# A graph kernel in six stages: the last stage's first buffers are filled earlier, one split is moved, bounds are held in registers

**Profiler page.** The page is one execution under the profiler, slowest core; times in us unless marked ns, Lnnn a source line. Parts: engine busy times, 40 slices in busy tenths (PEclk is TensorE's granted clock), DMA queues, the critical chain, the costliest instruction groups (busy, mean ns, idle before and its releaser), DMA issues. The chain is left out here.

```text
span 3300.7 us, 69930 instructions
## 1 busy us (share of the span) xinstructions
PE 2891.1 (88%) x16568; PEld 2412.4 (73%) x16568; DVE 2565.6 (78%) x6251; ACT 1798.2 (54%) x4294; POOL 2027.7 (61%) x2092
## 2 busy tenths in 40 slices
PE   6999999944999999999999966888865557999998
PEld 5888888833888888888888856777764555777776
DVE  6888888876777777777777756999984556888887
ACT  3887887851233333333333325777764555777777
POOL 6677677612455555555555555666657776777775
PEclk7999999976999999999999988999996668999999
DMA  7888888830112121212121217999977886777776
GB/s 225 282 285 288 286 283 286 283 110 29 50 61 67 60 67 61 66 60 66 61 65 62 67 43 258 340 341 338 343 280 199 228 224 183 233 232 232 234 231 207
DMA packets 265359, 603.35 MB, mean 183 GB/s; under 512 B 41735, under 2 KB 137625, under 8 KB 265172
## 3 DMA queue, kind: packets, MB, share of 16 engines
q1 hardware_dynamic: 199006, 463.56, 40.8%
q0 software_dynamic: 65856, 139.12, 15.6%
q10 hardware_dynamic: 438, 0.00, 0.0%
HBM read 408.85 MB, written 236.48 MB: 196 GB/s over the span
## 5 line engine op out<-in xcount | busy, mean ns | idle before, releaser
L1183 DVE SCALAR_TENSOR_TENSOR acc<-bank,beta_cols_sb,acc 128x256 f32<-128x256 f32 x1176 | 506.1, 478 | 284.0 <-PE bank L1249 267.3
L1247 PE MATMUL bank<-w_hi,hi 128*128 128x512 f32 x1568 | 615.2, 392 | 12.1 <-POOL lo L1082 12.1
L1249 PE MATMUL bank<-w_hi,lo 128*128 128x512 f32 x1568 | 611.3, 390 | 0.0
L1248 PE MATMUL bank<-w_lo,hi 128*128 128x512 f32 x1568 | 611.0, 390 | 0.0
L1710 POOL DMA_INDIRECT gin_e<-gcn_tab,lidx_e x392 | 410.9, 1048 | 121.2 <-issue 104.9
L1132 ACT ACTIVATE acc<-bank,beta_cols_sb 128x256 f32<-128x256 f32 x392 | 164.8, 474 | 567.1 <-PE bank L1249 556.0
L1738 PE MATMUL bank<-wc,rt_e 128*128 128x256 f32 x1568 | 392.4, 393 | 0.0
L1247 PEld LDWEIGHTS bank<-w_hi,hi 128*128 128x128 f32 x1568 | 295.0, 188 | 72.1 <-issue 12.3
L1249 PEld LDWEIGHTS bank<-w_hi,lo 128*128 128x128 f32 x1568 | 294.8, 188 | 61.7
L1248 PEld LDWEIGHTS bank<-w_lo,hi 128*128 128x128 f32 x1568 | 295.1, 188 | 59.8
L1738 PEld LDWEIGHTS bank<-wc,rt_e 128*128 128x128 f32 x1568 | 282.8, 190 | 75.4 <-issue 44.6
(11 more groups left out here) (261 smaller groups left out, 7612.9 us busy)
## 6 DMA issues: line engine op xcount, KB each, us to landing
node_tab<-nrow SPq DMA_DIRECT2D x98, 520.0 KB, 4.0
rin<-node_tab SPq DMA_DIRECT2D x98, 520.0 KB, 6.7
x_tab<-xo SPq DMA_DIRECT2D x98, 520.0 KB, 5.6
xn<-in_x SPq DMA_DIRECT2D x98, 512.0 KB, 5.2
xin<-in_x SPq DMA_DIRECT2D x98, 512.0 KB, 7.3
x1in<-x_tab SPq DMA_DIRECT2D x98, 512.0 KB
out_x<-xo_e SPq DMA_DIRECT2D x98, 512.0 KB, 2.7
gcn_tab<-trow SPq DMA_DIRECT2D x49, 520.0 KB
```

The source lines that it names most:

```text
L1183: nc.vector.scalar_tensor_tensor(acc[:, t % 2, h, :], bank[n][:, h * D:(h + 1) * D], beta_cols_sb[:, 2 * n + h, bass.ds(u, 1)], acc[:, t % ...
L1247: nc.tensor.matmul(bank[n][:, :], hi[:, s, a, e], w_hi[:, a, w], start=a == 0, stop=False)
L1248: nc.tensor.matmul(bank[n][:, :], hi[:, s, a, e], w_lo[:, a, w], start=False, stop=False)
L1249: last = nc.tensor.matmul(bank[n][:, :], lo[:, s, a, e], w_hi[:, a, w], start=False, stop=a == A - 1)
```

**Old kernel.**

- time, median of 3 runs: 3302.74 us (3302.24 to 3303.91)
- the profiled execution's own time: 3302.45 us
- its span: 3300.7 us
- TensorE busy: 2891.1 us, 88% of the span
- VectorE busy: 2565.6 us, 78%
- GpSimd busy: 2027.7 us, 61%
- ScalarE busy: 1798.2 us, 54%

**Computes.**

```python
# layer 0: attention with 8 heads; a node also has an edge to itself
h = einsum('nf,hfd->hnd', x, W)
e = leaky_relu(a_s[:, src] + a_d[:, dst], 0.2)
alpha = softmax of e over the edges of one target, per head
agg = sum over heads of gate_h * segment_sum(h_h[src] * alpha, dst)
ln = layer norm of (agg + gw @ bias + x);  x = layernorm(x + ln @ Wo.T + bo)
# layer 1: normalised graph convolution with weights w from edge_attr
norm = dinv[row] * ew * dinv[col]
out = segment_sum((x @ Wc)[row] * norm, col) + bc
x = layernorm(x + out)
```

**Patch.** The buffers `dt`, `hi`, `lo` of the product stage are now opened before the softmax stage, and block 0 is loaded and split there. The last stage's buffers are opened before the mask stage, which loads their first four blocks `xin`, copies four sets of indices and fills four `gin`. The bounds of the indirect DMAs are given as a register that is set once per stage.

```diff
 # softmax stage
+                    sp.dma_start(dt[:, 0, :, :]..., diff_t[0:1, :, :]...).then_inc(b_load[0], 16)
                     hold(sp, s_sig, 1, sp_gate)
...
                     link(nc.gpsimd.tensor_tensor(w_lo[:, :, :], w_sb[:, :, :], w_hi[:, :, :].bitcast(FP32), ALU.subtract))
+                    pool.wait_ge(b_hi, 1)
+                    nc.gpsimd.tensor_tensor(lo[:, 0, :, :], dt[:, 0, :, :], hi[:, 0, :, :].bitcast(FP32), ALU.subtract
+                                            ).then_inc(b_lo, 1)
...
                     nc.scalar.activation(w_hi[:, :, :], w_sb[:, :, :], ACT.Copy).then_inc(s_hi, 1)
+                    act.wait_ge(b_load[0], 16)
+                    nc.scalar.activation(hi[:, 0, :, :], dt[:, 0, :, :], ACT.Copy).then_inc(b_hi, 1)
 # product stage: load on SyncE, split on ScalarE and on GpSimd
+                        if isinstance(b, int) and b == 0:
+                            return
 # mask stage, GpSimd
+                    nc.gpsimd.memset(fill[:, :, :], 0.0).then_inc(e_tmpl, 1)
+                    hold(pool, e_tmpl, 1, pool_gate)
+                    nc.gpsimd.memset(fill[:, :, D:D + 1], 1.0).then_inc(e_tmpl, 1)
+                    last_row = nc.gpsimd.to_reg(N - 1)
...
-                                bounds_check=N - 1, oob_is_err=False).then_inc(d_rows[s], 16)
+                                bounds_check=last_row, oob_is_err=False).then_inc(d_rows[s], 16)
 # mask stage, VectorE, ahead of its pipeline
+                    for s in range(SL):
+                        nc.vector.tensor_copy(lidx[:, s, :], last_sb[:, s, :]).then_inc(e_lidx, 1)
 # mask stage, ScalarE, ahead of its pipeline
+                    act.wait_ge(e_tmpl, 2)
+                    for s in range(SL):
+                        nc.scalar.activation(gin[:, s, :, :], fill[:, :, :], ACT.Copy).then_inc(e_fill, 1)
 # mask stage, SyncE, ahead of its pipeline
+                    for s in range(SL):
+                        sp.dma_start(xin[:, s, :, :], node_rows(x1_tab, s, D, False)).then_inc(e_x[s], 16)
 # last stage: the same loads, memsets, copies and fills are taken out; gathers take a register, too
+                    last_row = nc.gpsimd.to_reg(EP - 1)
...
-                                bounds_check=EP - 1, oob_is_err=False).then_inc(e_rows[s], 16)
+                                bounds_check=last_row, oob_is_err=False).then_inc(e_rows[s], 16)
```

More of the change, by code:

```diff
@@ L301, in gather @@
                                     in_offset=bass.IndirectOffsetOnAxis(ap=idx[:, s, c:c + 1], axis=0),
-                                    bounds_check=N - 1, oob_is_err=False).then_inc(a_rows[s], 16)
+                                    bounds_check=last_row, oob_is_err=False).then_inc(a_rows[s], 16)
                     pipeline(pool, EB, SL, SL, [(0, gather)])
@@ L719, in build @@
         mats = ExitStack()
+        b_load = [nc.alloc_semaphore(f"b_load{s}") for s in range(2)]
+        b_hi = nc.alloc_semaphore("b_hi")
+        b_lo = nc.alloc_semaphore("b_lo")
+        dt = sb("dt", [P, 2, A, BLK], stack=mats)
+        hi = sb("hi", [P, 2, A, BLK], FP32R, stack=mats)
+        lo = sb("lo", [P, 2, A, BLK], FP32R, stack=mats)
         w_hi = sb("w_hi", [P, A, H * D], FP32R, stack=mats)
@@ L814, in _ @@
                     sp.dma_start(same_row, same_p[0:K, :]).then_inc(s_same_out, 16)
+                    sp.dma_start(dt[:, 0, :, :].rearrange("p a e -> p (a e)"),
+                                 diff_t[0:1, :, :].rearrange("o p c -> (o p) c")).then_inc(b_load[0], 16)
                     hold(sp, s_sig, 1, sp_gate)
@@ L1016, in build @@
         same_edges = same_row.rearrange("k c -> (k c)")
-        b_load = [sem(f"b_load{s}") for s in range(2)]
         b_mask = [sem(f"b_mask{s}") for s in range(2)]
-        b_hi = sem("b_hi")
-        b_lo = sem("b_lo")
         b_u = sem("b_u")
@@ L1043, in build @@
             mask = sb("mask", [P, 2, BLK], BF16, stack=ph)
-            dt = sb("dt", [P, 2, A, BLK], stack=ph)
-            hi = sb("hi", [P, 2, A, BLK], FP32R, stack=ph)
-            lo = sb("lo", [P, 2, A, BLK], FP32R, stack=ph)
             acc = sb("acc", [P, 2, 2, D], stack=ph)
@@ L1092, in fetch @@
                                 in_offset=bass.IndirectOffsetOnAxis(ap=get_idx[:, s, t:t + 1], axis=0),
-                                bounds_check=N - 1, oob_is_err=False).then_inc(b_rows[s], 16)
+                                bounds_check=last_row, oob_is_err=False).then_inc(b_rows[s], 16)
                     def finish(b, s, q):
@@ L1113, in put @@
                                 in_=grow[:, s, t, :], in_offset=None,
-                                bounds_check=N - 1, oob_is_err=False).then_inc(b_out[s], 16)
+                                bounds_check=last_row, oob_is_err=False).then_inc(b_out[s], 16)
                     hold(pool, b_pad, 3, pool_gate)
+                    last_row = nc.gpsimd.to_reg(N - 1)
                     pipeline(pool, EB, 2, 2, [(4, finish), (0, split), (2, fetch), (4, put)])
@@ L1523, in _ @@
                                              (2, scale), (OUT_LAG + 5, scale2)])
+        e_x = [sem(f"e_x{s}") for s in range(SL)]
+        e_lidx = sem("e_lidx")
+        e_fill = sem("e_fill")
+        e_tmpl = sem("e_tmpl")
+        e_rows = [sem(f"e_rows{s}") for s in range(SL)]
+        e_mix = sem("e_mix")
+        e_rt = sem("e_rt")
+        e_rt_sb = sem("e_rt_sb")
+        e_o = sem("e_o")
+        e_y = sem("e_y")
+        e_mv = sem("e_mv")
+        e_agg = sem("e_agg")
+        e_std = sem("e_std")
+        e_rstd = sem("e_rstd")
+        e_shift = sem("e_shift")
+        e_fin = sem("e_fin")
+        e_out = [sem(f"e_out{s}") for s in range(SL)]
+        e_ph = ExitStack()
+        xin = sb("x1in", [P, SL, TB, D], stack=e_ph)
+        lidx = sb("lidx_e", [P, SL, TB], I32, stack=e_ph)
+        fill = sb("fill_e", [P, TB, ROW], stack=e_ph)
+        gin = sb("gin_e", [P, SL, TB, ROW], stack=e_ph)
+        mix = sb("mix", [P, 4, D], stack=e_ph)
+        rt = sb("rt_e", [P, 8, A, P], stack=e_ph)
+        y = sb("y_e", [P, SL, TB, D], stack=e_ph)
+        xo = sb("xo_e", [P, SL, TB, D], stack=e_ph)
+        st = sb("st_e", [P, 4, 6], stack=e_ph)
+        mv = sb("mv_e", [P, SL, TB, 2], stack=e_ph)
+        rstd = sb("rstd_e", [P, SL, TB], stack=e_ph)
+        shift = sb("shift_e", [P, SL, TB], stack=e_ph)
         d_idx = sem("d_idx")
@@ L1648, in _ @@
                     hold(sp, d_out[1], 16 * (EB // 2), sp_gate)
[L1651 to L1680, removed]
+        with e_ph:
             with nc.Block() as block:
@@ L1685, in load @@
                     def load(b, s, q, last):
+                        if isinstance(b, int) and b < SL:
+                            return
                         hold(sp, e_y, 2 * (b + 1 - SL), sp_gate)
@@ L1700, in _ @@
                 def _(pool):
-                    nc.gpsimd.memset(fill[:, :, :], 0.0).then_inc(e_tmpl, 1)
-                    hold(pool, e_tmpl, 1, pool_gate)
-                    nc.gpsimd.memset(fill[:, :, D:D + 1], 1.0).then_inc(e_tmpl, 1)
+                    last_row = nc.gpsimd.to_reg(EP - 1)
                     def gather(b, s, q, last):
@@ L1751, in refill_used @@
                             refill(r // TB)
-                    act.wait_ge(e_tmpl, 2)
-                    for s in range(SL):
-                        refill(s)
                     def evacuate(g, r, q):
@@ L1780, in indices @@
                     def indices(g, r, q):
-                        if r % TB == 0:
+                        if r % TB == 0 and not (isinstance(g, int) and g < U):
                             s = r // TB
```

**Estimate beforehand.** TensorE was taken to bound the product stage and GpSimd to pace the mask stage. 3302.7 - 6.8 (product start) - 3.0 (last start) + 0.6 (mask start) = 3293.5 us, 8 times in 10 between 3284 and 3298.

**After the run.** New time over old: 0.9983, so close to no change.

The kernel took 3295.61 us (median of 14 runs, 3293.62 to 3298.92) against 3301.36 us before (14 runs, 3299.27 to 3303.91): ratio 0.9983, 95% interval [0.9975, 0.9991], which is 5.75 us less, between 3.0 and 8.3. The gain is clear of no change, and its median falls short of 0.2% (6.6 us), which lies inside the interval.

The account below looks back on a forecast made before the run.

Parts of the forecast that it names:

- start of the product stage: Product stage: with load and split done before the softmax stage ends, the first matmul goes at the stage's start, 6.8 us less.
- split beside the softmax stage: Softmax stage: the added load, copy and subtraction lie beside VectorE's chain there and cost nothing.
- start of the mask stage: Mask stage: the first gather's indices on VectorE come behind four small copies and a template, 0.6 us more, an estimate.
- start of the last stage: Last stage: filled early, the first gather can go at the stage's start instead of after ScalarE's fill, 3.0 us less.
- bounds in registers, outside the starts above: Indirect DMAs: GpSimd's sequencer hides the work of setting bounds, so holding them in registers brings nothing.
- strongest way to slower: Mask stage: four early 512 KB loads delay it four blocks of 5.3 us, giving 3314.7 us; slower by over 0.2%: 0.04.
- the forecast's other way: Mask stage: if the move were a sixth of the gap, 0.05 us for each of 196 gathers, another 10 us less.

**Why the prediction was right in its direction and range, and where its terms were off.**

The main cause of the outcome: the product stage's first matmul no longer waits for load, copy and subtraction. It now runs 0.2 us after the stage's start in place of 6.8, and TensorE, which bounds that stage, keeps it (from the first to the last start on the line of that matmul it is 1150.4 us before and 1150.2 after): with the first block's load and split moved alone the kernel took 3299.17 us against 3302.99. The rest is small terms of both signs, and 2.1 us of the gain go back to a collision that the forecast didn't have.

| term | forecast | shown by the traces, after against before |
|---|---|---|
| start of the product stage | -6.8 us | -6.7 |
| split beside the softmax stage | 0 | +2.1 |
| start of the mask stage | +0.6 | +0.6 |
| start of the last stage | -3.0 | -2.2 |
| bounds in registers, outside the starts above | 0 | -1.4 |
| sum | -9.2 | -7.6 |

- The start of the product stage was right to 0.1 us. What made the gap was the chain of load, copy and subtraction, and the row of the first matmul showed its end.
- "The load, the copy and the subtraction lie beside VectorE's chain and cost nothing" is the step that failed. The moved subtraction on GpSimd (2.34 us) started 0.02 us before VectorE's last multiply of the softmax stage, both read two operands from SBUF, and the multiply took 4.20 us in place of 2.08. When the subtraction was made to wait for the multiply, the multiply took 2.08 us again and the product stage started 2.1 us earlier after it; the load and the copy had stayed. The Trainium skill states this, in "SBUF — State Buffer", section "Who interferes with whom": a VectorE instruction with two SBUF inputs contends with a GpSimd instruction that reads SBUF, the ports that the two engines share are an exclusive lock, and the order of issue decides which one waits. The trace agrees: with the split moved alone, too, the subtraction went first, kept its 2.34 us, and the multiply (3.95 us) ended 1.88 us after it. The order of work in the kernel before had hidden the same danger: there the long subtraction of the weights ended at 778.52 us and the multiply began at 778.61.
- The mask stage's start came out at the forecast's 0.6 us, with 1.86 us to the first gather in place of 1.29, but by luck: two errors cancel. With the last stage's fill moved alone, the bounds still constants, the first gather came 0.9 us later (2.18 us), and the bounds in registers, forecast at nothing, gave 0.3 back.
- The forecast's strongest way to slower, four blocks of mask work lost to the four early loads, began and was made good. VectorE's first use of gathered rows came 9.7 us after the first gather in place of 6.8, and 9.84 and 9.95 us in the two other runs with the loads moved; that it is the loads, and not the copies and fills moved with them, was not shown apart. But GpSimd kept its gaps of 0.30 us and its last gather came 256.2 us after the first, against 256.7 before. With the fill moved alone the kernel took 3300.86 us, no more than the 3302.99 before.
- The last stage's start was mis-sized: 2.2 us, not 3.0. The forecast let the gather start where the template's memset had started, 4.6 us after ScalarE's last copy (2740.78 to 2745.39); it started 5.4 us after it (5.3 to 5.4 in all three runs with the fill moved), 0.8 us later than the memset did. What lies in those 0.8 us is not shown.
- "Bounds in registers bring nothing" was right for stretches and wrong behind a wait. In the mask stage 196 gathers ran in 256.2 us with the move that puts a constant bound into a register ahead of each and without it, so the forecast's other way, 10 us from 196 shorter gaps, didn't come. But where GpSimd stands idle for another engine and then issues a store at once, the move lies on the path: at the product stage's end the idle time before such a store fell from 2.91 to 2.38 us, twice in the last two blocks. From the last start on the product's first matmul line to the next stage's start it was 47.6 us in place of 48.9 (1948.8 to 1997.77 before, 1942.9 to 1990.50 after); it was 48.9 in all three traces with constant bounds and 47.3 to 47.6 in the three with registers. With registers alone the kernel took 3300.14 us, 2.85 less than the 3302.99 before. The rows that the forecast took the zero from had GpSimd busy with the gather before; they don't speak for an idle GpSimd.

The time lies in the stated range partly by luck. The forecast's gain of 9.2 us is outside the measured 3.0 to 8.3; it started from 3302.7 us, where the 14 runs of the kernel before have 3301.36, and the collision's 2.1 us and the last stage's 0.8 are offset in part by the 1.4 that the forecast put at nothing.

The sum of -7.6 us is near the 7.9 between the two profiled executions, which is in part chance: 1.5 us of the 7.9 are there by the end of the first stage, and stretches outside the table give 1.2 back. Stages that a run did not change differ between executions: the first stage's last GpSimd instruction came between 644.4 and 646.4 us in the six traces, without order by what was changed. The medians are 5.75 apart, with 3.0 to 8.3 as the interval; the split, the fill and the registers, each alone, gave 3.8, 2.1 and 2.85 us, 8.8 together. So which of the small terms the median lacks isn't settled. The forecast gave 0.76 to a gain over 0.2%; the measured 0.17% lies 0.85 us under it, less than the 2.1 that the collision took. With the subtraction behind the multiply the kernel took 8.2 us less than the kernel before, 0.28%.

**What to carry to other kernels.**

Work that moves under another stage's critical chain isn't free because its engine is idle: look which instruction of the chain runs at that moment, and whether one of the two reads two operands from SBUF on VectorE while the other reads SBUF on GpSimd. Here one wait, which put the subtraction behind the multiply, took the 2.1 us back. And the register move ahead of an indirect DMA of GpSimd cost nothing here in a stretch of gathers 1.31 us apart, and about 0.5 us behind a wait that had left the engine idle. So price such work separately for the stretch and for the first instruction after a wait.

**What the runs showed of the hardware that was not expected.**

A register move on GpSimd's sequencer lasts 29 ns by its record, but where the engine stood idle its removal brought the next indirect DMA 0.5 us forward (idle before it 2.38 us against 2.91). With the move, the wait stands on the move: it came 0.04 us after ScalarE's squares ended, and the DMA 0.76 us behind it. Without it the wait stands on the DMA, which started 0.28 us after the squares. Two moves on that line of the kernel never start less than 0.54 us apart. That GpSimd's sequencer makes the DMA ready in this time, and without the move does so during the wait, fits these rows; no run tried it apart.
